# A two-layer graph attention network: both layers' sums turned back so that nodes, not channels, lie on partitions

## The edit

`finish` turns each window of `acc` on TensorE into a PSUM bank with 125 nodes on partitions (node 4p+b of a window lies on partition p). There ScalarE makes the node's own weight and scales its own row, which is read back from the table in HBM; VectorE joins both into `U`, which stays in SBUF; squares are made by ScalarE, running sums of `U` and the squares by GpSimd, and two sets of ones-matmuls give the sums over all nodes on every partition. Scale and offset of the norm are rows of 96, repeated on 125 partitions. For the second table VectorE applies them and the activation to `U` in place, and TensorE transposes `U` to `Y`, as the first table does with `xn`. The last stage works on `U` in place: ScalarE makes the residual again from `x` (loaded during `finish(1)`) and the kept means and deviations, GpSimd adds the norm's offset, VectorE does the rest, and SP stores. `y_d`, the copies of the weights' rows and the last transposition are gone. `acc` is cleared for the second layer by one GpSimd memset, before by VectorE window by window. The diff without most of the removed lines (they are in the listing above):

```diff
-        y_d = [dram(f"y_d{l}", [C, N]) for l in range(2)]
...
         spare = big[:, RING * CT * ROW:N]
-        z_rows = big[:, 0:N].bitcast(BF16).rearrange("p (z n) -> p z n", z=2)
...
         none = none.bitcast(BF16).rearrange("p (b k d) -> p b k d", b=2, k=2)
+        h_in, turned_w, sums_w, stats, x_tail = parts(arena, RING * BPW * ROW, 4 * BXW, 2 * BXW, 6 * C, X_LOAD * BXW)
+        h_in = h_in.rearrange("p (b k c) -> p b k c", b=RING, k=BPW)
+        turned_w = turned_w.rearrange("p (b k c) -> p b k c", b=4, k=BPW)
...
+        x_homes = [room[:, k * X_LOAD * BXW:(k + 1) * X_LOAD * BXW] for k in range(3)] + [side[:, 0:X_LOAD * BXW], x_tail]
...
         bank_turn = [psT, psX]
         bank_rows = [psTab, psH, psU, psE]
-        bank_tab = [psTab, psH]
-        bank_z = [psD, psZ]
+        bank_back = [psT, psX, psD, psZ]
         bank_sum = [psD, psZ]
...
+        def of_back(w):
+            return bank_back[w % RING][0:BLOCK, 0:BPW * SUMS].rearrange("p (b c) -> p b c", b=BPW)
+        def u_of(w):
+            return U[:, w * BPW:(w + 1) * BPW, :]
+        def x_of(w):
+            at = w % X_LOAD * BXW
+            return x_homes[w // X_LOAD][0:BLOCK, at:at + BXW].rearrange("p (b c) -> p b c", b=BPW)
+        def wide(row):
...
                     w = i * RING + r
-                    sp.wait_ge(s["y_ready"], l * NW + w + 1)
-                    passed()
-                    sp.dma_start(y_d[l][:, cols(w)], Y[0:C, r, :]).then_inc(ring["y_written"][r], 16)
                     sp.wait_ge(s["tab_copied"], l * NW + w + 1)
                     passed()
...
             def load_inputs(l):
...
                 sp.wait_ge(s["edges_done"], l + 1)
...
+                for w in range(NW):
+                    if w >= RING:
+                        sp.wait_ge(s["weighed"], l * NW + w + 1 - RING)
                     passed()
...
+                    sp.dma_start(h_in[0:BLOCK, w % RING, :, :], of_window(table, w)).then_inc(ring["h_landed"][w % RING], 16)
+                    k = w // RING
+                    if l == 1 and w % RING == RING - 1 and k < len(x_loads):
+                        first, n = x_loads[k]
+                        sp.dma_start(x_homes[k][0:BLOCK, 0:n * BXW].rearrange("p (w c) -> p w c", c=BXW),
+                                     x[first * WIN:(first + n) * WIN, :].rearrange("(w p b) c -> p w (b c)", p=BLOCK, b=BPW)).then_inc(x_loaded[k], 16)
             store_windows(0)
...
+            for w in range(NW):
+                home = out_written[w % len(out_written)]
+                sp.wait_ge(s["out_ready"], w + 1)
+                if w >= len(out_written):
+                    sp.wait_ge(home, 16 * (w // len(out_written)))
                 passed()
...
+                sp.dma_start(of_window(out, w), x_of(w)).then_inc(home, 16)
+            for k, home in enumerate(out_written):
...
+            def finish(l):
+                pool.wait_ge(s["edges_done"], l + 1)
+                made.link(pool.memset(sums_w[0:BLOCK, :, :, :], 0.0))
+                for w in range(NW):
+                    pool.wait_ge(s["shifted"], l * NW + w + 1)
+                    made.start(pool.tensor_tensor(sums_w[0:BLOCK, 0, :, :], sums_w[0:BLOCK, 0, :, :], u_of(w), ALU.add))
+                    pool.wait_ge(s["squared"], l * NW + w + 1)
+                    if w > 0:
+                        pool.wait_ge(s["added_up"], l * NW + w)
+                    pool.tensor_tensor(sums_w[0:BLOCK, 1, :, :], sums_w[0:BLOCK, 1, :, :], squares_u[0:BLOCK, w % 2, :, :], ALU.add).then_inc(s["added_up"], 1)
+                    made.settle()
...
             edges_one(pool, unordered, fast, general)
+            finish(0)
+            pool.wait_ge(s["sums_turned"], NW)
+            pool.memset(acc[:, :], 0.0).then_inc(s["acc_clear"], 1)
             pool.wait_ge(s["flag_two_ready"], 1)
...
+            finish(1)
+            pool.wait_ge(s["gn_ready"], 2)
+            for w in range(NW):
+                pool.wait_ge(s["hres_made"], w + 1)
+                pool.tensor_tensor(turned_w[0:BLOCK, w % 4, :, :], turned_w[0:BLOCK, w % 4, :, :], wide(gn_off), ALU.add).then_inc(s["hro_made"], 1)
...
             def finish(l):
...
+                def self_weights(w):
+                    if w >= NW:
+                        return
+                    act.wait_ge(s["sums_turned"], l * NW + w + 1)
+                    act.activation(z_col[0:BLOCK, 1, w * BPW:(w + 1) * BPW], of_back(w)[:, :, C + 1], ACT.Exp, scale=-1.0).then_inc(s["self_weight"], 1)
+                def weigh(w):
+                    act.wait_ge(s["z_made"], l * NW + w + 1)
+                    act.wait_ge(ring["h_landed"][w % RING], nth("h_landed", l, w))
+                    if w >= 2:
+                        act.wait_ge(s["u_made"], l * NW + w - 1)
+                    for b in range(BPW):
+                        k = w * BPW + b
+                        last = act.activation(weighed_h[0:BLOCK, w % 2, b, :], h_in[0:BLOCK, w % RING, b, 0:C], ACT.Copy, scale=z_col[0:BLOCK, 1, k:k + 1])
+                    last.then_inc(s["weighed"], 1)
+                def square(w):
+                    if w < 0:
+                        return
+                    act.wait_ge(s["shifted"], l * NW + w + 1)
+                    if w >= 2:
+                        act.wait_ge(s["added_up"], l * NW + w - 1)
+                    act.activation(squares_u[0:BLOCK, w % 2, :, :], u_of(w), ACT.Square).then_inc(s["squared"], 1)
+                self_weights(0)
+                self_weights(1)
+                for w in range(NW):
+                    self_weights(w + 2)
+                    weigh(w)
+                    square(w - 1)
+                square(NW - 1)
                 act.wait_ge(s["gn_var"], l + 1)
...
+                act.activation(shift, tmp_s, ACT.Sqrt).then_inc(s["gn_std"], 1)
             for k, (w, n) in enumerate(x_loads):
...
+            def first_turn(l, i, r):
+                n = l * NW + i * RING + r
+                act.wait_ge(s["xt_done"], n + 1)
+                since(act, "projected", n + 1 - RING)
                 act.activation(Y[0:C, r, :], bank_turn[PAIR[r]][0:C, 0:WIN], ACT.Copy).then_inc(s["y_ready"], 1)
...
+                copy_table(l, *step(i, r, -COPY_LAG))
+            def make_table(l):
+                over(act, NW, lambda i, r: first_turn(l, i, r))
+                for w in range(max(NW - COPY_LAG, 0), NW):
+                    copy_table(l, w // RING, w % RING)
+            make_table(0)
             act.wait_ge(s["flag_ready"], 1)
             unordered = act.value_load(flag[0:1, 0:1], min_val=0, max_val=1)
             edges_one(act, unordered, fast, general)
...
+            make_table(1)
             act.wait_ge(s["flag_two_ready"], 1)
             unordered = act.value_load(flag_two[0:1, 0:1], min_val=0, max_val=1)
             edges_two(act, unordered, fast, general)
             finish(1)
...
+            act.wait_ge(s["gn_ready"], 2)
+            for w in range(NW):
+                act.wait_ge(x_loaded[w // X_LOAD], 32)
+                if w >= 4:
+                    act.wait_ge(s["v_made"], w - 3)
+                for b in range(BPW):
+                    k = w * BPW + b
+                    last = act.activation(turned_w[0:BLOCK, w % 4, b, :], x_of(w)[:, b, :], ACT.Relu, bias=xs[0:BLOCK, 1, k:k + 1], scale=xs[0:BLOCK, 0, k:k + 1])
+                last.then_inc(s["hres_made"], 1)
         @block.tensor
...
+                def turn_sums(w):
+                    if w >= RING:
+                        pe.wait_ge(s["u_made"], l * NW + w + 1 - RING)
+                    for b in range(BPW):
+                        last = pe.transpose(of_back(w)[:, b, :], acc[0:SUMS, w * WIN + b:(w + 1) * WIN:BPW], ident[0:SUMS, 0:SUMS])
+                    last.then_inc(s["sums_turned"], 1)
                 pe.wait_ge(s["edges_done"], l + 1)
...
+                for w in range(RING):
+                    turn_sums(w)
+                pe.wait_ge(s["u_made"], l * NW + 1)
+                for b in range(BPW):
+                    last = pe.matmul(psTab[0:BLOCK, 0:C], ones[0:BLOCK, 0:BLOCK], U[:, b, :], start=(b == 0), stop=(b == BPW - 1))
+                last.then_inc(s["shift_sum"], 1)
+                for w in range(RING, NW):
+                    turn_sums(w)
+                pe.wait_ge(s["added_up"], (l + 1) * NW)
+                for z, bank in enumerate((psE, psU)):
+                    for b in range(BPW):
+                        last = pe.matmul(bank[0:BLOCK, 0:C], ones[0:BLOCK, 0:BLOCK], sums_w[0:BLOCK, z, b, :], start=(b == 0), stop=(b == BPW - 1))
...
+            def first_turn(l, i, r):
                 w = i * RING + r
...
+                n = l * NW + w
+                pe.wait_ge(s["xn_ready"], n + 1)
+                since(pe, "y_ready", n + 1 - 2)
                 for b in range(BPW):
...
+                    normal = xn[0:BLOCK, r, b, :] if l == 0 else U[:, w * BPW + b, :]
```

(137 more changed lines are left out.)

166 lines of the change are left out of this document (12 added, 154 removed).

## What the kernel has to compute

```python
def reference(x, src, dst, ...):                    # x 12500 x 96, 400000 edges sorted by dst
    h = jnp.maximum(_layernorm(x, axis=-1), 0.0)
    residual = h                                    # self loops are appended to src, dst
    h = _gat_conv(h, src, dst, W1, att_src1, att_dst1, b1, N)
    h = _leaky(_graph_norm(h, gn_weight, gn_bias, gn_mean_scale), 0.01)
    h = _gat_conv(h, src, dst, W2, att_src2, att_dst2, b2, N)
    h = _graph_norm(h, gn_weight, gn_bias, gn_mean_scale)
    return x + _leaky(h + residual, 0.01)

def _gat_conv(x, src, dst, W, a_src, a_dst, b, n_nodes):
    h = x @ W.T
    e = _leaky((h @ a_src)[src] + (h @ a_dst)[dst], 0.2)
    ex = jnp.exp(e - segment_max(e, dst)[dst])
    alpha = ex / segment_sum(ex, dst)[dst]
    return segment_sum(h[src] * alpha[:, None], dst) + b

def _graph_norm(x, weight, bias, mean_scale):
    xc = x - mean_scale * jnp.mean(x, axis=0)
    return weight * xc * rsqrt(jnp.mean(xc * xc, axis=0) + 1e-5) + bias
```

## The kernel as it stood

| | |
|---|---|
| time, median of 3 | 6653.78 us (6651.81 to 6653.84) |
| the profiled execution | 6648.93 us, span 6646.9 us |
| busy: PE / DVE / ACT / POOL | 4354.6 / 4169.7 / 3537.3 / 4627.6 us |
| chain that ended last | POOL 68%, issue 23%, PE 4%, DMA 3%, DVE 1% |
| indirect loads of POOL (L749) | x4875, 4612.1 us, 946 ns each |

### Its profile

One profiled execution on the slowest core, in us unless ns is written; L12 is line 12 of the kernel. 1 busy time (PEld: TensorE's weight loads), 2 busy tenths in 40 slices (PEclk: granted clock), 3 DMA queues, 4 the chain that ended last, 5 costly groups with the idle time before them and its releaser, 6 DMA issues.

```text
span 6646.9 us, 115169 instructions
## 1 busy us (share of the span) xinstructions
PE 4354.6 (66%) x26107; PEld 3273.5 (49%) x26107; DVE 4169.7 (63%) x11055; ACT 3537.3 (53%) x9267; POOL 4627.6 (70%) x4894
## 2 busy tenths in 40 slices
PE   4677766667677677766677556656656666656665
PEld 4455555555555555554453444444444444445442
DVE  5777777777777777764565345655655655655635
ACT  2455555555555555555565355655655656656644
POOL 2777777777777777777770577777777777777750
PEclk7655556555555555555575555755755755755755
DMA  4222222222222222232222322222222222222213
GB/s 127 61 61 58 58 59 59 58 59 60 58 59 60 58 58 60 58 58 62 54 62 51 74 62 54 63 63 54 63 63 54 63 63 54 62 64 54 62 39 109
DMA packets 356584, 411.51 MB, mean 62 GB/s; under 512 B 198054, under 2 KB 265929, under 8 KB 355054
## 3 DMA queue, kind: packets, MB, share of 16 engines
q0 software_dynamic: 156000, 247.42, 18.8%
q1 hardware_dynamic: 196836, 154.04, 8.4%
q10 hardware_dynamic: 3250, 4.80, 0.2%
HBM read 334.92 MB, written 72.03 MB: 61 GB/s over the span
## 4 chain that ended last, share of the span: by engine, by line
POOL 68%; issue 23%; PE 4%; DMA 3%; DVE 1%; SPq 1%; POOLq 0%; ACT 0%; DVEq 0%; ACTq 0%
POOL big L749 68%; PE bank L1317 1%; PE bank L1090 1%; DMA out_dram<-room 1%; DMA y_d<-room 1%; DMA room<-y_d 0%; PE bank L1318 0%; PE bank L1155 0%; DMA big<-in_x_dram 0%; PE bank L1314 0%; DMA head_a<-table 0%; SPq L465 0%; PE bank L1329 0%; PE bank L1213 0%; PE bank L1120 0%
## 5 line engine op out<-in xcount | busy, mean ns | idle before, releaser
L749 POOL DMA_INDIRECT big<-table,c_idx x4875 | 4612.1, 946 | 1798.8 <-issue 1484.8
L838 ACT ACTIVATE side<-bank 64x512 bf16<-64x512 f32 (+1 forms) x1365 | 737.1, 540 | 1703.6 <-PE bank L1120 1570.6
L1155 PE MATMUL bank<-room,big 128*98 128x64 f32 x9750 | 1572.3, 335 | 1.0
L1155 PEld LDWEIGHTS bank<-room,big 128*98 128x98 f32 x9750 | 1473.9, 248 | 16.7
L826 ACT ACTIVATE big<-big,c_w 128x97 f32<-128x97 f32 x4875 | 1393.3, 365 | 0.1
L1120 PE MATMUL bank<-ident,room 128*64 128x128 f32 x4875 | 1193.1, 388 | 142.0 <-ACT side L838 77.6
L1512 DVE TENSOR_TENSOR arena<-bank,arena 125x500 f32 x979 | 663.3, 677 | 374.8 <-DVE arena L1512 85.9
L1120 PEld LDWEIGHTS bank<-ident,room 128*64 128x64 f32 x4875 | 688.9, 157 | 333.1 <-issue 186.8
L1181 PE MATMUL bank<-arena 128*125 128x250 bf16 x1958 | 554.9, 401 | 446.9 <-DVE arena L1512 305.3
L1240 PE MATMUL bank<-ident,c_v 128*25 128x128 f32 x195 | 79.9, 410 | 1025.5 <-DVE c_v L1637 1025.5
L1635 DVE TENSOR_REDUCE c_own<-bank 128x50 f32<-128x150 f32 x195 | 61.0, 313 | 921.8 <-DMA big<-table,c_idx 893.3
(11 more groups left out here) (255 smaller groups left out, 5335.9 us busy)
## 6 DMA issues: line engine op xcount, KB each, us to landing
big<-table,c_idx POOLq DMA_INDIRECT x4875
counts_d<-arena SPq DMA_DIRECT2D x89, 488.3 KB
big<-table SPq DMA_DIRECT2D x150, 193.4 KB
arena<-counts_d SPq DMA_DIRECT2D x6, 3125.0 KB
a_win<-table SPq DMA_DIRECT2D x975, 0.5 KB
room<-y_d SPq DMA_DIRECT2D x75, 187.5 KB, 2.5
table<-room SPq DMA_DIRECT2D x50, 193.4 KB
y_d<-room SPq DMA_DIRECT2D x50, 187.5 KB, 5.8
```

Of the source, the lines that this page charges most:

```text
L749: pool.indirect_dma_start(rows[:, r, t, :], None, table, bass.IndirectOffsetOnAxis(ap=c_idx[:, r, t:t + 1], axis=0)).then_inc(ring["gather ...
L838: act.activation(onehot_t[0:W, k % TURN_BUFS, 0:n * P], psX[0:W, 0:n * P], ACT.Copy).then_inc(s["onehot_copied"], 1)
L1155: last = pe.matmul(bank_sum[PAIR[r]][0:SUMS, k * W:(k + 1) * W], rows[:, r, t, 0:SUMS], onehot[:, r, t, :], start=(t % GT == 0), stop=(t % ...
```

## Forecast, written ahead of the run

Edge phases, paced by GpSimd's indirect loads, were taken as untouched, with savings only in the stages around them. Normalisations -10 and -10, second table +21, last stage -30, first table -4 sum to -33: 6621 us, between 6588 and 6648.

## On the chip

The kernel needs nearly the same time, 0.36% less.

The change makes the kernel a little faster: 6627.83 us (median of 7 runs, 6626.24 to 6630.28) against 6653.39 us (median of 7, 6647.81 to 6655.59) for the kernel before on the same chip. The ratio is 0.9964, with a 95% interval from 0.9954 to 0.9974.

The account below looks back on a forecast made before the run.

Parts of the forecast that it names:

- second table: Building the second table: TensorE now also turns the normalised nodes, about 75 us against 54, so +21 us.
- last stage: From 6553.6 us to the end: no transposition or load in the chain, 63 us against 93, so -30 us.
- second normalisation: Normalisation after the second edge phase: taken like the first, 95 us against 105, so -10 us.
- four VectorE operations of 384 columns, 0.55 each, give 2.2 us a window: Final stage: VectorE's work sets 55 us, plus some 8 us for filling and the last store, 63 us.
- the strongest way to a slower kernel: VectorE with GpSimd, or handoffs, stretch normalisation windows to 4 us, final-stage windows to 3: about 6681 us; slower by over 0.2%: 0.07.
- -10 each time: Both normalisations: 3.2 us for each of 25 windows plus some 15 us, 95 us against 105.
- First normalisation: From the first edge phase's end to the second table's first projection: 95 us against 105, so -10 us.
- a circle of ScalarE's scalings, VectorE's sums and some small operations: Each normalisation window: scalings 1.46 us, sums 1.0, tiny operations and handoffs about 0.7; about 3.2 us, 80 us for 25.
- what stands around the windows: Each normalisation outside its 25 windows: some 15 us of first turns and statistics.
- 49.6 + 23.1 = 72.7 us: TensorE's busy time in the first table, taken as the model for the second: about 75 us, VectorE hidden under it.
- First table: Building the first table: no copy of Y to store, TensorE nearly always busy, so about -4 us.

## Afterwards

### Why the prediction was right on the whole and wrong in its stages

The forecast was 6621 us, 33 us faster; measured were 6627.8 us, 25.6 us faster by the medians. Sign and range held. The terms did not all hold, and the total came close in part by luck: the second table came out 15 us cheaper than forecast, the last stage and the second normalisation 11 and 12 us dearer. The stages below are those of the two profiled executions, 19.4 us apart.

**The main cause of the gain is the last stage, and there the end of a circle of DMAs.** That stage went from 93.3 to 74.0 us, 19.3 of the 19.4 us. Before, four buffers turned between loading `Y`, storing the output and loading x behind that store, 14 us for four windows. With only the loads of x taken out of the old kernel the stage took 57.2 us and the whole 6614.9 us (one run), with the old layout and its transposition still in place. The changed kernel loads x ahead, into space of its own, and keeps everything else in SBUF. The prediction said that neither a transposition nor a load would be left in the chain, and expected 63 us; it is the loads that counted. Not run was the old layout with x loaded ahead into a space of its own, so what the turned layout adds to that is open.

**Last stage, -30 forecast, -19.3 measured: the failed step is "four VectorE operations of 384 columns, 0.55 each, give 2.2 us a window".** Two errors lie in it, in opposite directions. Back to back the operations start 0.47 us apart, 1.87 us a window. But about once a window one of them is held by the GpSimd addition of the norm's offset that runs beside it and takes 1.34 us, so a window took 2.67 us (5.34 for two). Without those additions the stage took 53.9 us and the kernel 6611.5 us; with additions of the same size on a tile that nothing waits for, 73.6 us and 6629.4 us. So it is not the handoff from GpSimd to VectorE but the shared running: 20 us, 0.8 for each of 25 windows. The prediction named operations of VectorE and GpSimd that stretch each other as the strongest way to a slower kernel, and gave them no part in the sum.

The Trainium skill, page "SBUF — State Buffer", section "Who interferes with whom", says that a VectorE instruction with two SBUF inputs contends with a GpSimd instruction that reads SBUF and not with one that only writes it, and that the one of two contending instructions that issues first keeps the shared ports while the other is blocked. This case agrees: a VectorE addition that came 0.08 us behind a GpSimd addition took 1.34 us for 0.54; under GpSimd's memset the two-input operations kept their 0.26 us, while a one-input operation from SBUF to SBUF waited for its end and took 4.76 us for 0.21. The page also says that `tensor_scalar`, which that one is, can run in a mode that uses both ports; that fits the last number.

**Second normalisation, -10 forecast, +1.9 measured: the step that failed is "-10 each time".** It took the two as alike. In the second, five loads of x of 960,000 bytes each are issued among the loads of own rows on the same queue. Behind each of them the next row load held SP for 3.4 to 3.9 us at its issue, and ScalarE could start on it only 13 to 14 us after that issue began. With the loads of x moved behind all own rows the normalisation took 86.4 us in place of 104.2, and the kernel 6614.4 us. So this placing cost 17.8 us; without it the term would have been -16. The prediction gave the loads of x no term: it kept them out of the last stage's chain, and did not ask what they delay where they now stand.

**First normalisation, -10 forecast, -5.8 measured.** The prediction had a window go in a circle of ScalarE's scalings, VectorE's sums and some small operations, 3.2 us in all. That was right in kind and too dear: a window took 2.71 us. The four scalings, shown 0.363 us each, start 0.27 apart and take 1.17 us, not 1.46; the sums take 0.99, as forecast; the rest takes 0.55, not 0.7. In return what stands around the windows took 30 us and not 15: 7.7 until the first scaling, 22.2 from the last window to the first projection. Of these 4.5 us are GpSimd's memset of the sums, which holds one VectorE operation; with the memset started later, the second table began 4.1 us earlier.

**Second table, +21 forecast, +6.1 measured: the failed step is "49.6 + 23.1 = 72.7 us", a sum of busy times.** The transpositions do make TensorE the limit, as forecast, but a window took 2.60 us (1.77 for the projections, the products of `Y` with the weights, and 0.83 for the turning). The profile shows 1.97 and 1.04 us for the same matmuls, as each group overlaps the next by 0.2 us, and 25 such sums are 75 us. The first table of the kernel before, on which the forecast leans, took itself only 64.7 us from its first transposition to its last projection. And the old second table took 56.2 us and not 54: the chain of waits leaves its last projection 0.3 us after its start.

**From the table to the second edge phase, no term, -2.5 measured.** In the kernel before, the small loads of indices that the first indirect load needs stand behind stores of `Y` on SP's queue, and VectorE could start on them 6.5 us after the first of three was issued, in the changed kernel after 4.5 us. That fits, and no run tests it.

**First table, -4 forecast, none measured.** The first indirect load came at 131.94 us against 132.19. TensorE was the limit before and after: it was busy 60.6 of the 62 us from 55 to 117 us before and all of them after, with 2.60 us for an undisturbed window in both, and the stores of `Y` ran beside it.

### What to carry to other kernels

In the old last stage a load waited for the store of the same buffer, and other loads stood behind that load in one queue, so the stage ran at the speed of the transfers' latency (14 us a turn, with the DMA engines busy for 0.46 of the time); breaking such a ring was worth more here than removing operations. When work moves to GpSimd to relieve VectorE, price it by what it holds: a GpSimd addition of 1 us beside two-input VectorE operations cost this kernel 0.8 us each time. An estimate from these rows, not run: as a fifth VectorE operation the addition would cost 0.47 us a window, 0.33 less, or 8 us over the stage. And a large load that is prefetched into an earlier stage belongs where nothing urgent is issued behind it on its queue: five such loads cost 17.8 us here.

### What was not expected of the hardware

- A load of 193.4 KB behind one of 960,000 bytes on the same queue was used 13 to 14 us after its issue began, and the one issued next landed 9.8 to 10.8 us after its issue; the first of the stage, which had nothing ahead of it, took 4.0 us. The issue behind a large load alone held SP for 3.4 to 3.9 us, against 0.26 us where no large load was ahead.
- VectorE operations of 384 columns are shown 0.54 to 0.57 us long but start 0.47 us apart when nothing lies between them, so four of them take 1.87 us.
- When the GpSimd addition started 0.02 us ahead of a VectorE operation (with the additions on a tile that nothing waits for), that operation kept its 0.55 us and the addition took 1.42 us, and the VectorE operation after it was held (1.35 us). Which of the two is held is thus not told by the shown starts to within a few hundredths of a microsecond.
